# Second graph layer: normalisation scalars of the sum of messages made for seven tiles at once

**Profiler page.** The page is one execution under the profiler, slowest core; times in us unless marked ns, Lnnn a source line. Parts: engine busy times, 40 slices in busy tenths (PEclk is TensorE's granted clock), DMA queues, the critical chain, the costliest instruction groups (busy, mean ns, idle before and its releaser), DMA issues. The chain is left out here.

```text
span 4035.7 us, 84849 instructions
## 1 busy us (share of the span) xinstructions
PE 3108.9 (77%) x20061; PEld 2706.7 (67%) x20061; DVE 3260.7 (81%) x12506; ACT 2104.4 (52%) x4932; POOL 2434.7 (60%) x2973
## 2 busy tenths in 40 slices
PE   2899999999788888779999459990006888677776
PEld 1899999999667777557777347770005666566665
DVE  4577788888677777578888889996668999888887
ACT  0344444444357777657777326664434666544444
POOL 1788788888365665377777113336762333477776
PEclk7999999999889999889999779995558999899999
DMA  1576655544345444355555148876767888777775
GB/s 55 96 120 121 123 122 123 123 123 123 92 153 183 181 179 177 145 152 167 170 170 166 48 138 253 254 241 201 228 185 212 272 265 270 235 212 220 228 232 175
DMA packets 566731, 699.58 MB, mean 173 GB/s; under 512 B 95170, under 2 KB 508570, under 8 KB 556252
## 3 DMA queue, kind: packets, MB, share of 16 engines
q1 hardware_dynamic: 431196, 519.83, 41.9%
q0 software_dynamic: 78592, 122.93, 14.1%
q10 hardware_dynamic: 56448, 51.41, 3.7%
HBM read 493.70 MB, written 257.72 MB: 186 GB/s over the span
## 5 line engine op out<-in xcount | busy, mean ns | idle before, releaser
L847 PE MATMUL bank<-mlp_x_high,w 128*128 128x256 f32 x1568 | 439.1, 280 | 0.0
L848 PE MATMUL bank<-mlp_x_low,w 128*128 128x256 f32 x1568 | 438.8, 280 | 0.0
L849 PE MATMUL bank<-mlp_x_high,w 128*128 128x256 f32 x1568 | 438.5, 280 | 0.0
L908 ACT CAST mlp_x_high<-bank 128x512 fp32r<-128x512 f32 x196 | 115.4, 589 | 574.3 <-PE bank L860 574.3
L1279 PE MATMUL bank<-w_res,main_xT 128*128 128x256 f32 x1560 | 404.4, 390 | 0.0
L1904 POOL TENSOR_TENSOR sc_res<-sc_rows,bl_all 128x256 f32<-128x256 f32 x196 | 150.7, 769 | 329.4 <-ACT sc_rows L668 329.4
L1725 POOL TENSOR_TENSOR gc_msg<-gc_h,score 128x256 f32<-128x256 f32 x196 | 121.2, 618 | 358.2 <-PE bank L1766 229.5
L2042 PE MATMUL bank<-w_gcn,gn_aggT 128*128 128x256 f32 x784 | 227.6, 415 | 111.2 <-DVE gn_y L2079 110.8
L1279 PEld LDWEIGHTS bank<-w_res,main_xT 128*128 128x128 f32 x1560 | 274.4, 196 | 47.7 <-issue 2.4
L847 PEld LDWEIGHTS bank<-mlp_x_high,w 128*128 128x128 f32 x1568 | 295.2, 188 | 0.0
L849 PEld LDWEIGHTS bank<-mlp_x_high,w 128*128 128x128 f32 x1568 | 294.6, 188 | 0.0
(11 more groups left out here) (460 smaller groups left out, 11835.9 us busy)
## 6 DMA issues: line engine op xcount, KB each, us to landing
main_xin<-x SPq DMA_DIRECT2D x39, 1280.0 KB
out<-main_y SPq DMA_DIRECT2D x39, 1280.0 KB
x_src<-mlp_xs SPq DMA_DIRECT2D x196, 128.0 KB
state<-mlp_rows SPq DMA_DIRECT2D x196, 128.0 KB
gs_xs<-x_src SPq DMA_DIRECT2D x196, 128.0 KB
h_src<-gs_h SPq DMA_DIRECT2D x196, 128.0 KB
gc_h<-h_src SPq DMA_DIRECT2D x196, 128.0 KB
gc_own<-state SPq DMA_DIRECT2D x196, 128.0 KB, 3.2
```

Source lines behind the costliest of these rows:

```text
L847: pe.matmul(out_ap, high, x_high[:, q, c, :], start=c == 0, stop=False)
L848: pe.matmul(out_ap, high, x_low[:, q, c, :], start=False, stop=False)
L849: ins = pe.matmul(out_ap, low, x_high[:, q, c, :], start=False, stop=c == 2 * FC - 1)
```

**Timings so far.**

| | before |
|---|---|
| median of 3 executions | 4034.43 us (4033.83 to 4039.66) |
| profiled execution, its own time | 4037.59 us |
| span of the profiled execution | 4035.7 us |
| mean granted TensorE clock | 0.912 of full speed |
| TensorE matmuls busy, whole span | 3108.9 us (77%) |
| VectorE busy | 3260.7 us (81%) |
| ScalarE busy | 2104.4 us (52%) |
| GpSimd busy | 2434.7 us (60%) |
| `gat_sum`: first selection matmul to last normalised row | about 2370.1 to 2733.9 us |

**Reference program.**

```python
def _layernorm(x, axis=-1, eps=1e-05):
    m = jnp.mean(x, axis=axis, keepdims=True)
    v = jnp.var(x, axis=axis, keepdims=True)
    return (x - m) / jnp.sqrt(v + eps)
...
    # second layer, its end
    out = jax.ops.segment_sum(h_src * attn[..., None], dst, num_segments=n)
    return out.reshape(n, H * D) + bias
...
x = _layernorm(x + _L1_gnn_ref(x, ...), axis=-1)
```

**Modification.** The statistics of each tile are still taken tile by tile (one step later, lag 11), but mean and variance are no longer aggregated for each tile. After the seventh tile of a group VectorE combines the statistics of all seven with five operations on 128x7 values (lag 12), ScalarE takes one root for the seven (lag 13), and VectorE one reciprocal and one shift (lag 14). The normalised rows, their product and their store move from lags 13 and 14 to 21 and 22, and `y` gets two buffers of seven tiles instead of one. The own rows are added on TensorE as before.

```diff
@@ -1687,7 +1687,7 @@
 
 def gat_sum(nc, d, m):
 
-    names = ["sel_done", "weigh_done", "agg_done", "carry_done", "sum_done", "y_done", "zero_done", "k_done"] + NORM_SEMS
+    names = ["sel_done", "weigh_done", "agg_done", "carry_done", "sum_done", "y_done", "zero_done", "k_done"] + GROUP_SEMS
     ctx, s = phase(nc, "gat_sum", names, ["h_in", "own_in", "state_out"], [("key_in", 2)])
     with ctx:
         def sb(name, shape, dt=F32):
@@ -1695,8 +1695,8 @@
         key, same, cont = sb("key", [P, 2, RING * P + 1]), sb("same", [P, RING, P]), sb("cont", [P, RING, P])
         h, own, msg = sb("h", [P, RING, FEAT]), sb("own", [P, RING, FEAT]), sb("msg", [P, 2, FEAT])
         aggT, junk = sb("aggT", [P, 2, FC, P]), sb("junk", [P, 2, FEAT])
-        y, rows = sb("y", [P, RING, FEAT]), sb("rows", [P, RING, FEAT])
-        v = norm_space(sb)
+        y, rows = sb("y", [P, 2, RING, FEAT]), sb("rows", [P, RING, FEAT])
+        v = group_space(sb)
         p_agg, p_y = m.bank[0:2], m.bank[2:4]
 
         with nc.Block() as block:
@@ -1731,19 +1731,19 @@
             @block.scalar
             def _(act):
                 def step(g, u):
-                    if k := tile_at(g, u, 14):
+                    if k := tile_at(g, u, 22):
                         hold(act, s.rows_done, k.t + 1)
                         act.dma_start(tile_rows(m.state[2], k.t), rows[:, k.slot, :]).then_inc(s.state_out[k.slot], 16)
-                    if k := tile_at(g, u, 13):
+                    if k := tile_at(g, u, 21):
                         wait(act, s.state_out[k.slot], 16 * k.turn)
                         wait(act, s.k_done, k.t - (RING - 1))
-                        norm_rows(act, s, v, rows[:, k.slot, :], y[:, k.slot, :], k)
-                    if k := tile_at(g, u, 11):
-                        norm_root(act, m, s, v, k)
+                        group_rows(act, s, v, rows[:, k.slot, :], y[:, k.half, k.slot, :], k)
+                    if (k := tile_at(g, u, 13)) and k.slot == RING - 1:
+                        group_root(act, m, s, v, k)
                     if k := tile_at(g, u, 9):
                         act.wait_ge(s.sum_done, k.t + 1)
-                        act.copy(y[:, k.slot, :], p_y[k.pair][:, 0:FEAT]).then_inc(s.y_done, 1)
-                run_steps(act, step, 14)
+                        act.copy(y[:, k.half, k.slot, :], p_y[k.pair][:, 0:FEAT]).then_inc(s.y_done, 1)
+                run_steps(act, step, 22)
 
             @block.tensor
             def _(pe):
@@ -1774,25 +1774,33 @@
                 dve.wait_ge(s.zero_done, 1)
 
                 def step(g, u):
-                    if recip := tile_at(g, u, 12):
-                        norm_recip(dve, s, v, recip)
-                    if k := tile_at(g, u, 14):
+                    over = tile_at(g, u, 14)
+                    over = over if over and over.slot == RING - 1 else None
+                    last = tile_at(g, u, 12)
+                    last = last if last and last.slot == RING - 1 else None
+                    if over:
+                        group_recip(dve, s, v, over)
+                    if last:
+                        group_gap(dve, s, v, last)
+                    if k := tile_at(g, u, 22):
                         wait(dve, s.k_done, k.t - 1)
                         dve.wait_ge(s.rows_done, k.t + 1)
                         dve.scalar_tensor_tensor(junk[:, k.pair, :], rows[:, k.slot, :], 1.0, m.k_row[:], ALU.mult, ALU.mult,
                                                  accum_out=col(m.k_dst, k.t)).then_inc(s.k_done, 1)
-                    if stats := tile_at(g, u, 10):
-                        dve.wait_ge(s.y_done, stats.t + 1)
-                        norm_stats(dve, s, v, y[:, stats.slot, :], stats)
-                    if recip:
-                        norm_shift(dve, s, v, recip)
+                    if over:
+                        group_shift(dve, s, v, over)
+                    if last:
+                        group_square(dve, s, v, last)
+                    if k := tile_at(g, u, 11):
+                        dve.wait_ge(s.y_done, k.t + 1)
+                        group_stats(dve, s, v, y[:, k.half, k.slot, :], k)
                     if k := tile_at(g, u, 7):
                         carry_over(dve, s, aggT, cont, p_agg, k, FC, s.sum_done)
-                    if stats:
-                        norm_aggregate(dve, s, v, stats)
+                    if last:
+                        group_var(dve, s, v, last)
                     if k := tile_at(g, u, 5):
                         select(dve, m, s, key, same, cont, k)
-                run_steps(dve, step, 14)
+                run_steps(dve, step, 22)
 
 
 def load_sources(sp, m, s, xs, free, k):
```

**Estimate beforehand.** VectorE was taken to bound the stage before at 1.823 us per tile, TensorE after at 1.73; 4034.4 - 18 (pace) + 5 (longer stage end) = about 4021.5 us, predicted as 4022 us, range 4014 to 4032.

**After the run.** Change in run time: -0.17%.

| | before | after |
|---|---|---|
| median of 20 executions each | 4034.61 us (4027.6 to 4040.03) | 4027.48 us (4021.72 to 4034.14) |
| ratio, with its 95% interval | | 0.9983 (0.9976 to 0.999) |
| span of the profiled execution | 4035.7 us | 4028.1 us |
| VectorE busy, whole span | 3260.7 us | 3197.9 us |
| granted TensorE clock | 0.912 | 0.910 |

The kernel is 7.1 us faster (by the interval, 4.0 to 9.7 us). The trace splits this: 195 steps came 0.095 us sooner, 18.6 us together, and the end of the stage became 9 us longer. From the first copy to the first row of the next stage that leaves 9.7 us.

What follows compares the result with a forecast made beforehand.

Steps and rivals of the forecast that it cites:

- That VectorE bound the stage before, though TensorE was as busy: Mid-stage before the change: VectorE, busy for all of 295.00 us, is the bound, though TensorE's matmuls fill 294.86 us.
- That the fewer instructions, not the longer lag, would give the pace: Per tile: taking aggregation, reciprocal and shift from VectorE brings the faster pace; the longer lag only costs 5 us.
- That TensorE would take over at 1.73 us, so that 0.09 and not 0.14 us per tile comes back: After the change TensorE's 1.73 us per tile is the bound; over some 190 tiles 17 to 18 us come back.
- The group's burst of small operations: Once in seven tiles: VectorE's small operations should fit into the slack between carry and transposing matmul.
- VectorE's account of 0.22 us less and 0.08 us more, ending at 1.68 us: Per tile: three small operations removed, seven new ones at 0.08 us each per group; 1.823 - 0.22 + 0.08 = 1.68 us.
- The end of the stage at 5 us: Rows lag the copies by twelve steps, not four; the end takes 8 to 10 us against 3.8, giving back 5 us.
- the forecast gain of 12: Whole kernel: 18 us won by the pace, 5 us given back at the stage's end, from 4034.4 to about 4021.5 us.

**Why the prediction was nearly right, and where it missed.**

**Main cause.** A tile of this stage took 1.823 us before and 1.728 us after, which is 18.6 us over 195 steps. Before, VectorE's own work was 1.776 us per tile (measured with GpSimd's multiply halved), more than TensorE's 1.73, so TensorE followed VectorE; and in this state GpSimd's multiply held up VectorE's compares at nearly every tile, which stretched the 1.776 to 1.823. Making the scalars for seven tiles at once took VectorE's own work to 1.664 us at most (measured in the changed kernel with the multiply halved and TensorE's bias matmul left out). That is less than TensorE's 1.73, and TensorE sets the pace: in mid-stage it never waits for VectorE, which is idle for 3.2 of 295 us. Because the rows now follow the copies by twelve steps instead of four, the stage's end took back 9 us. What is left is the measured 7.1 us (ratio 0.9983, 0.9976 to 0.999).

**That VectorE bound the stage before, though TensorE was as busy:** right as far as TensorE goes. With TensorE's bias matmul taken out of the kernel before, the time stayed (ratio 0.9996, 0.9987 to 1.0006) and the copies still came every 1.818 us. But VectorE's full 1.823 us were not all its own work. With the multiply halved the tile took 1.776 us, so by this measure about half of the 0.095 us that the change gained per tile is the end of a hold, and the other half is VectorE's work above TensorE's pace.

**That the fewer instructions, not the longer lag, would give the pace:** right. With the longer lag alone the pace stayed 1.823 us and the kernel was 11.8 us slower than before.

**That TensorE would take over at 1.73 us, so that 0.09 and not 0.14 us per tile comes back:** right, at 1.728 us. The sign was in the stage's first steps of the kernel before, where VectorE waited for TensorE and TensorE's first matmul of a tile came 1.73 us after the last. The group's burst of small operations held nobody: no wait of TensorE for VectorE stands among the waits of the changed kernel in mid-stage.

**VectorE's account of 0.22 us less and 0.08 us more, ending at 1.68 us:** close, at 1.664 or less, but it lacked a term. It started from 1.823 us as VectorE's own work, and 0.047 of that was no instruction: the second of its two compares on the key came only when GpSimd's multiply ended. From 1.776 to at most 1.664 us the work fell by at least 0.112 us; whether by the 0.14 of the prediction is not shown. The lacking term changed nothing in the forecast, because TensorE's 1.73 us was read for itself. The Trainium skill, "SBUF — State Buffer", section "Who interferes with whom", says that VectorE in a two-port mode, which a `tensor_scalar` can enter, and GpSimd share a port pair, and that the second to issue blocks fully. The trace of the changed kernel without the bias matmul agrees in this: with a multiply of 0.61 us begun 0.17 us before it, the first compare lasted 0.52 us instead of 0.27, and VectorE's next operation started at the multiply's end. No run here shows in which mode the compare ran.

**The end of the stage at 5 us:** this is the step that failed in size. The prediction took twelve rows "at ScalarE's 0.60 us each, plus the store's issue", 8 to 10 us in all. They took 12.9, since ScalarE waits for its own row before it issues the store, and a row then costs 1.13 us. The kernel before showed this spacing at its end: its last three rows started at 2731.64, 2732.77 and 2733.90 us. The longer lag alone, without the grouped scalars, made the same end, 12.8 us. With the last twelve stores issued by SyncE it was 7.0 us, and the kernel 10.6 us faster than before (0.9974, 0.9962 to 0.9985). The end so cost about 9 us instead of 5, and that is 4 of the 5 us between the forecast gain of 12 and the measured 7.1. What the other 1 us is, no run shows. The ratio's middle, 0.17% faster, so lies within 0.2%, to which the prediction gave 0.19, and not beyond it, to which it gave 0.76; the interval reaches into both.

**What stays open.** The stage gained 9.7 us in the two traces and the kernel 7.1 in the medians. The interval covers both. Outside this stretch the code is the same; what the eight traces spent there lay between 3655 and 3669 us (3666.5 before, 3668.6 after) and did not follow the kernels, so the 2.6 us can't be assigned. That the loop through the multiply closes where TensorE follows VectorE is read from the traces (closed at 1.823, 1.818 and 1.815 us per tile, open at 1.728) and was not tested by itself. The changed kernel with its bias matmul and half the multiply was not run; it would show whether TensorE alone holds the 1.728 us.

**What the prediction did not see** is how near the other side was. With the bias matmul left out, 0.21 us less work per tile on TensorE, the changed kernel ran at 1.815 us per tile and was 11.5 us slower than the kernel before (1.0035, 1.0022 to 1.0047). There TensorE is quicker than VectorE and follows it, and a loop closes: VectorE's second compare feeds the selection matmuls on TensorE, these release GpSimd's multiply, and the multiply holds up VectorE's compares until it ends, 1.82 us in all. The kernel before, without the bias matmul, ran at 1.818 us, so there the grouped scalars gained nothing. With the multiply cut from 0.61 to 0.40 us the changed kernel without the matmul ran at 1.664 us per tile and 22.8 us faster than before (0.9942, 0.9926 to 0.9959). The change gained because TensorE stayed the slower of the two.

**What to carry to other kernels.**

Before counting what a relieved engine gives back, find a stretch in which it was idle and read the next engine's pace there: that is the new bound. A longer software pipeline is paid once at each stage's end, at the cost of a whole turn of the last engine's loop (here 1.13 us a row, not the 0.60 of its instruction), so price this end by the start-to-start spacing of the last rows in the trace before, and keep stores that wait for a result off the engine that makes the rows. Shortening the slower engine's work can shift who follows whom into a collision, so look for one operation whose duration doubled.

**What the runs showed of the hardware that was not expected.**

- A VectorE compare of 128x128 f32 with a scalar operand had a median of 0.24 us with GpSimd's multiply halved, and lasted 0.52 us when a multiply of 0.61 us had started 0.17 us before it; its record ended 0.08 us after the multiply's.
- Such a collision can keep itself in step: the compare feeds the matmul that releases the next multiply. The mean over the stage was 1.815 us per tile where VectorE needed at most 1.664 and TensorE, as an estimate, 1.728 - 0.21 = 1.52 us.
- Small VectorE operations of 128x7 elements last 0.16 us in the records and stand 0.08 us apart.
- A wait of ScalarE for its own result and the issue of a store from its queue put 0.53 us between two rows. With the stores on SyncE's queue seven rows took 3.55 us, 0.49 us from start to start though each is recorded with 0.60.
